# A table of token slots and eight fixed first blocks for the routed expert layer of a two-layer decoder

**Profile.** One profiled execution on the slowest core, in us unless ns is written; L12 is line 12 of the kernel. 1 busy time (PEld: TensorE's weight loads), 2 busy tenths in 40 slices (PEclk: granted clock), 3 DMA queues, 4 the chain that ended last, 5 costly groups with the idle time before them and its releaser, 6 DMA issues.

```text
span 1546.5 us, 23343 instructions
## 1 busy us (share of the span) xinstructions
PE 1332.0 (86%) x9071; PEld 1125.5 (73%) x9071; DVE 1060.6 (69%) x1729; ACT 570.7 (37%) x1171; POOL 815.4 (53%) x762
## 2 busy tenths in 40 slices
PE   6996999999989989978888999986865499999990
PEld 6985788778868868865666666665653399999990
DVE  4655766776576576634477777877774488888886
ACT  3666211211111121113344444443432366666652
POOL 4343766556656566623133244344533678888852
PEclk9997999999999999989899999998876699999995
DMA  5100333223223322210333044144210656666625
GB/s 169 37 20 2 113 96 116 82 83 95 82 82 98 92 82 82 89 40 23 114 115 107 16 122 102 48 94 122 83 35 15 237 192 228 231 221 213 208 72 163
DMA packets 58044, 163.23 MB, mean 106 GB/s; under 512 B 10598, under 2 KB 26185, under 8 KB 50000
## 3 DMA queue, kind: packets, MB, share of 16 engines
q1 hardware_dynamic: 45760, 100.13, 22.2%
q0 software_dynamic: 12176, 61.63, 11.3%
HBM read 136.47 MB, written 27.08 MB: 106 GB/s over the span
## 4 chain that ended last, share of the span: by engine, by line
PE 62%; DVE 19%; issue 6%; ACT 5%; DMA 5%; SPq 2%; POOL 2%; ACTq 0%; POOLq 0%; DVEq 0%
PE bank L388 14%; PE bank L390 13%; PE bank L389 13%; PE bank L1210 9%; PE bank L396 5%; DVE topE L1714 2%; DVE shiftE L1723 2%; PE bank L1052 2%; DVE hid_hi L1589 2%; SPq L717 2%; DMA split_qk<-qk_lo 2%; DVE hf L1605 2%; PE bank L1128 1%; PE bank L1039 1%; ACT x_tok L436 1%
## 5 line engine op out<-in xcount | busy, mean ns | idle before, releaser
L520 POOL TENSOR_TENSOR wpiece_lo<-wraw,wpiece_hi 128x1024 fp32r<-128x1024 f32 x88 | 216.6, 2461 | 7.4
L1591 DVE TENSOR_TENSOR hid_lo<-hf,hid_hi 128x512 fp32r<-128x512 f32 x96 | 217.2, 2262 | 3.3
L388 PE MATMUL bank<-hid_hi,wpiece_lo 128*128 128x512 f32 x512 | 203.0, 396 | 13.3 <-DVE hid_lo L1591 13.3
L390 PE MATMUL bank<-hid_hi,wpiece_hi 128*128 128x512 f32 x512 | 201.4, 393 | 0.0
L389 PE MATMUL bank<-hid_lo,wpiece_hi 128*128 128x512 f32 x512 | 201.2, 393 | 0.0
L518 POOL TENSOR_SCALAR wpiece_hi<-wraw 128x1024 fp32r<-128x1024 f32 x88 | 95.3, 1083 | 190.7 <-PE bank L390 186.7
L1589 DVE CAST hid_hi<-hf 128x512 fp32r<-128x512 f32 x96 | 75.9, 790 | 128.6 <-ACT hf L1326 127.5
L1326 ACT ACTIVATE hf<-bank,ffn_scales 128x512 f32<-128x512 f32 x64 | 44.2, 690 | 296.6 <-PE bank L390 296.6
L636 POOL TENSOR_SCALAR staging<-staging 128x1024 f32<-128x1024 f32 x64 | 66.6, 1041 | 136.7 <-ACT staging L1411 136.5
L388 PEld LDWEIGHTS bank<-hid_hi,wpiece_lo 128*128 128x128 f32 x512 | 97.4, 190 | 38.7 <-DVE hid_lo L1591 18.7
L1411 ACT ACTIVATE staging<-bank 128x512 f32<-128x512 f32 x128 | 70.0, 596 | 117.4 <-PE bank L1128 82.2
(11 more groups left out here) (337 smaller groups left out, 3694.7 us busy)
## 6 DMA issues: line engine op xcount, KB each, us to landing
wraw<-in_C_w SPq DMA_DIRECT2D x88, 512.0 KB, 3.5
split_qk<-qk_hi SPq DMA_DIRECT2D x64, 128.0 KB, 2.4
split_qk<-qk_lo SPq DMA_DIRECT2D x64, 128.0 KB, 2.4
xt_lo<-split_qk SPq DMA_DIRECT2D x8, 1024.0 KB, 5.7
xt_hi<-split_qk SPq DMA_DIRECT2D x8, 1024.0 KB, 7.9
yc<-y_rows SPq DMA_DIRECT2D x16, 256.0 KB, 6.2
ctx_raw<-in_ctxT SPq DMA_DIRECT2D x16, 192.0 KB, 4.1
xraw<-in_xT SPq DMA_DIRECT2D x8, 256.0 KB, 3.3
```

The lines of the kernel that those rows point to most:

```text
L388: pe.e.matmul(o, sl, mh, start=start and i == 0, stop=False)
L390: made = pe.e.matmul(o, sh, mh, start=False, stop=stop and i == n - 1)
L520: pool.e.tensor_tensor(pair[1], raw, f(pair[0]), ALU.subtract).then_inc(done, 1)
L1591: dve.e.tensor_tensor(lo[:, o, :], hf[o % 2][:, :], f(hi[:, o, :]), ALU.subtract).then_inc(s_hid, 1)
```

**Old kernel.**

| what | value |
|---|---|
| time, median of 3 runs | 1553.85 us (1551.19 to 1558.5) |
| profiled execution | 1548.51 us, span 1546.5 us |
| granted TensorE clock, mean | 0.93 |
| TensorE matmul / weight load busy | 86% / 73% |
| VectorE / ScalarE / GpSimd busy | 69% / 37% / 53% |
| DMA | 163.23 MB, mean 106 GB/s |
| last batch's slots known, first expert product | 1194.8 us, 1221.5 us |
| expert stage at full rate | from about 1256 us to about 1500 us |

**Reference program.**

```python
# layer 0: attention with a small convolution (A), cross similarity (B), gated FFN of ternary weights (C)
# layer 1: linear attention (D), cross attention with 16 heads (E), experts (F), last layer norm (G)
p    = softmax(x @ gate_w)                 # (2048 tokens, 8 experts)
w, e = top2(p); w = w / w.sum()            # two shares and two experts per token
h    = gelu(x @ w1[e] + b1[e])             # 256 -> 1024
y    = h @ w2[e] + b2[e]                   # 1024 -> 256
out  = layernorm(x + w_0 * y_0 + w_1 * y_1)
```

**Modification.**

- A new DRAM table `x_slots` has a row of 256 numbers for every slot. In each batch GpSimd scatters the rows of x into it, one indirect transfer for each of the two 128-token halves and each of the two experts, so four more per batch; the scatters of the codes move one step later. `x_rows` stays. The first 256 rows of each expert are filled with zeros early in the program.
- The first 8 of the 23 blocks are the first 256 slots of experts 0 to 7, whatever the counts; 15 further blocks are placed by the counts as before. The first eight read weights and rows of x by plain transfers on the SyncE queue. The weights of blocks 0 and 1 are loaded before the last batch of stage E ends.
- The code table is read in two parts, and the codes of the blocks are put in order at the start of block 1 instead of ahead of block 0.
- VectorE splits the first weights before it works out the counts, and ScalarE loads the Gelu table at the last batch's gate. Buffers are declared in another order, and some semaphores are shared.

```diff
-NBK = (TOPK * B * S - NE) // BT + NE
+NMORE = (TOPK * B * S - NE) // BT
+NBK = NE + NMORE
+CODES_AT = (1, 0)
...
-        items.append((e + 13, 5, "EFIN", (b,), (0, 1, 2, 4, 4, 5, 7, 8)))
+        items.append((e + 13, 5, "EFIN", (b,), (0, 1, 2, 4, 4, 5, 7, 8, 9)))
...
+        x_slots = nc.dram_tensor("x_slots", (NE * B * S, D), F32, kind="Internal").ap()
...
+        def first_rows(i):
+            return x_slots[i * B * S:i * B * S + BT, :].rearrange("(t p) d -> p t d", p=P)
...
# GpSimd
                     elif step == 7:
                         if b < B - 1:
                             add_seen(pool, b)
-                        pool.wait_ge(w_empty, 16)
+                        pool.wait_ge(w_empty, 16 * (1 + NE))
                         pool.wait_ge(s_slot, b + 1)
+                        pool.wait_ge(s_x["E"], b + 1)
+                        for t in range(TT):
+                            for j in range(TOPK):
+                                pool.e.indirect_dma_start(
+                                    x_slots, bass.IndirectOffsetOnAxis(ap=slot[b % 2][:, t, j:j + 1], axis=0),
+                                    x_tok[:, b * TT + t, :], None).then_inc(w_slots, 16)
+                    elif step == 8:
                         for t in range(TT):
                             for j in range(TOPK):
                                 pool.e.indirect_dma_start(
...
-            pool.wait_ge(s_frow, 1)
-            for i in range(2):
-                pool.wait_ge(w_codes[i], 16 * 4 * (B // 2))
-            gather(block_codes[:, :], slot_codes.rearrange("(r s) one -> r (s one)", s=BT), row_i[0:NBK, 0:1], l_bc)
-            gather_weights(0)
-            gather_x(0)
-            for j in (1, 2):
-                gather_weights(j)
-                gather_x(j)
             for n in range(AHEAD):
                 split_w(n)
             for name, step, (j, q) in FS:
                 n = j * NQ + q
                 if step == 0:
-                    if q == 2 and j + 3 < NBK:
+                    if (j, q) == (0, 1):
+                        pool.wait_ge(s_frow, 1)
+                        for i in range(2):
+                            pool.wait_ge(w_codes[i], 16 * 4 * (B // 2))
+                        gather(block_codes[1][:, :], slot_codes.rearrange("(r s) one -> r (s one)", s=BT), row_i[0:NMORE, 0:1], l_bc)
+                    if q == 2 and NE <= j + 3 < NBK:
                         gather_weights(j + 3)
                         gather_x(j + 3)
...
# SyncE
+                    for i in range(NE):
+                        load(first_rows(i), zeros[:, None, :].to_broadcast([P, BR, D]), w_empty)
...
+            def first_weights(j):
+                rows = slice(j * P, (j + 1) * P)
+                if j >= 4:
+                    old = use["F", "h", j - 4, NQ - 1]
+                    sp.wait_ge(old.drained, old.done)
+                load(w1raw[j % 4][:, :], a["F_w1"][rows], l_first[j % 4])
+                if j >= 4:
+                    old = use["F", "y", j - 4]
+                    sp.wait_ge(old.drained, old.done)
+                load(w2raw[j % 4][:, :], a["F_w2"][rows], l_first[j % 4])
+            def first_x(j):
+                if j >= 4:
+                    old = use["F", "x", j - 4]
+                    sp.wait_ge(old.filled, old.full)
+                load(xg[j % 4][:, :, :], first_rows(j), l_rows[j % 4])
...
                 elif name == "EPRE" and step < 3:
                     stack_heads(b, step - 1)
+                    if (b, step) == (B - 1, 2):
+                        last = use["D", "o", b]
+                        sp.wait_ge(last.drained, last.done)
+                        for j in range(2):
+                            first_weights(j)
...
+            sp.wait_ge(s_slot, B)
+            sp.wait_ge(w_slots, 16 * 4 * B)
+            first_x(0)
+            first_x(1)
+            for j in range(2, NE):
+                if j == 4:
+                    for i in range(2):
+                        sp.wait_ge(w_codes[i], 16 * 4 * (B // 2))
+                    load(block_codes[0][:, :], slot_codes[0:NE * B * S].rearrange("(e s) one -> e (s one)", e=NE)[:, 0:BT], l_codes)
+                first_weights(j)
+                first_x(j)
...
# TensorE
-            u = use["F", "i"]
-            pe.wait_ge(s_codes, 1)
-            pe.wait_ge(u.drained, u.turn)
-            transposes(pe, [(u.ap[:, t * NBK:(t + 1) * NBK], block_codes_f[:, t * P:(t + 1) * P]) for t in range(BR)]).then_inc(u.filled, 1)
...
+                    if (j, q) == CODES_AT:
+                        u = use["F", "i"]
+                        pe.wait_ge(s_codes, 2)
+                        pe.wait_ge(u.drained, u.turn)
+                        transposes(pe, [(u.ap[:, t * NBK + k * NE:t * NBK + (NBK if k else NE)], block_codes_f[k][:, t * P:(t + 1) * P])
+                                        for t in range(BR) for k in range(2)]).then_inc(u.filled, 1)
...
# ScalarE
+                        if b == B - 1:
+                            act.e.activation(top_e[0][:, :], minus_half[:, :], ACT.Gelu)
```

More of the change, by code:

```diff
@@ L171, in bank_order @@
             out += [((name[0], key, *args), upper)] if key else []
-    out += [(("F", "n"), low), (("F", "i"), low), (("F", "x", 0), low)]
+    out += [(("F", "n"), low), (("F", "x", 0), low)]
     for name, step, (j, q) in FS:
+        if (step, j, q) == (0, *CODES_AT):
+            out.append((("F", "i"), low))
         if step == 0 and q == NQ - 2 and j + 1 < NBK:
@@ L330, in build @@
         aw = ring(4, lambda i: sbp(f"aw{i}", [P, 2, 3 * P]))
+        acc, ctok2, cT2, rin2 = {}, {}, {}, {}
+        for k in "DE":
+            acc[k], ctok2[k], rin2[k] = sbp(f"acc_{k}", [P, 2, S]), sbp(f"ctxtok_{k}", [P, TT, D]), sbp(f"rin_{k}", [P, NH])
+            cT2[k] = [sbp(f"ctxT_{k}_{n}", [P, KC, S], F32R) for n in ("hi", "lo")]
+        xe = [sbp(f"xe_{n}", [P, KC, S], F32R) for n in ("hi", "lo")]
+        v_e = ring(2, lambda i: sbp(f"v_e{i}", [P, TT, NH, 32]))
+        eq, ek = hilo("eq", [P, KC, D], part, "right"), hilo("ek", [CK, 2, D], part, "right")
+        ev, eo = hilo("ev", [CK, 2, D], part, "right"), hilo("eo", [P, KC, D], part, "right")
+        ebq, ebk = sbp("ebq", [P, KC]), sbp("ebk", [P, KC])
+        ebv, ebo = sbp("ebv", [P, D]), sbp("ebo", [P, D])
         qk_raw, qk_hi, qk_lo = sbp("qk_raw", [P, KC, S]), sbp("qk_hi", [P, KC, S], F32R), sbp("qk_lo", [P, KC, S], F32R)
@@ L353, in build @@
         s_seen, s_slot = sem("r_seen"), sem("r_slot")
+        w_slots = sem("w_slots")
         w_rows, w_codes = ring(2, lambda i: sem(f"w_rows{i}")), ring(2, lambda i: sem(f"w_codes{i}"))
         sbf = lambda name, shape, dt=F32: sb(name, shape, dt, fpart, "right")
-        w1raw, w2raw = ring(4, lambda i: sbf(f"w1raw{i}", [P, W1C])), ring(4, lambda i: sbf(f"w2raw{i}", [P, W2C]))
-        w1 = ring(4, lambda i: hilo(f"w1{i}", [P, KC, PAIR * P], fpart, "right"))
-        w2 = ring(6, lambda i: hilo(f"w2{i}", [P, PAIR, D], fpart, "right"))
+        w1raw, w2raw, w1, w2 = [], [], [], []
+        for i in range(6):
+            if i < 4:
+                w1raw.append(sbf(f"w1raw{i}", [P, W1C]))
+                w2raw.append(sbf(f"w2raw{i}", [P, W2C]))
+                w1.append(hilo(f"w1{i}", [P, KC, PAIR * P], fpart, "right"))
+            w2.append(hilo(f"w2{i}", [P, PAIR, D], fpart, "right"))
         xg = ring(4, lambda i: sbf(f"xg{i}", [P, BR, D]))
@@ L377, in build @@
         w_y = ring(3, lambda i: sem(f"w_y{i}"))
-        l_yc = ring(B, lambda i: sem(f"l_yc{i}"))
+        l_yc = [*((x, 64) for x in (*l_xt, *l_x)), *((x, 128) for x in l_ctx), (l_stage[0], 64), (l_stage[1], 80)]
+        l_first, l_rows, l_codes = ring(4, lambda i: sem(f"l_first{i}")), ring(4, lambda i: sem(f"l_rows{i}")), sem("l_codes")
         s_frow, s_fw, s_codes, s_slots, s_tok = (sem(f"f_{n}") for n in ("row", "w", "codes", "slots", "tok"))
@@ L508, in add_seen, with x_landed @@
             line.e.tensor_tensor(seen[:, :], f(seen[:, :]), f(both[b % 2][:, 1, :]), ALU.add).then_inc(s_seen, 1)
+        def first_rows(i):
+            return x_slots[i * B * S:i * B * S + BT, :].rearrange("(t p) d -> p t d", p=P)
+        def x_landed(line, j):
+            if j < NE:
+                line.wait_ge(l_rows[j % 4], 16 * (j // 4 + 1))
+            else:
+                line.wait_ge(l_xg[j % 4], 16 * BR * ((j - NE) // 4 + 1))
         def w1_cols(j, q):
@@ L659, in gather_weights @@
                 pool.wait_ge(s_fw, 1)
[L660 to L667, removed]
+                old = use["F", "h", j - 4, NQ - 1]
+                pool.wait_ge(old.drained, old.done)
+                gather(w1raw[j % 4][:, :], a["F_w1"], wrow_i[:, j - NE:j - NE + 1], l_w1[j % 4])
+                old = use["F", "y", j - 4]
+                pool.wait_ge(old.drained, old.done)
+                gather(w2raw[j % 4][:, :], a["F_w2"], wrow_i[:, j - NE:j - NE + 1], l_w2[j % 4])
             def gather_x(j):
@@ L672, in gather_x @@
```

(74 more changed lines are left out.)

49 lines of the change are left out of this document (23 added, 26 removed).

**Forecast.** The prediction took TensorE to bound most of the expert stage (49.62 of 50 us busy), so only the passage, start and stage E change: -8.5 - 3.5 + 7 + 1.5 = -3.5 us, giving 1550.5 us, range 1542 to 1561.

**After the run.** Change in run time: +0.36%.

| | before | after |
|---|---|---|
| time, median of 42 runs each | 1551.65 us (1541.05 to 1566.49) | 1557.27 us (1547.96 to 1567.28) |
| ratio after to before | | 1.0036, 95% interval 1.0021 to 1.0052 |
| profiled execution | 1548.51 us, span 1546.5 us | 1557.42 us, span 1555.6 us |

The change makes the kernel slower by 5.6 us. The forecast of 1550.5 us, a gain of 3.5 us on the 1553.85 us of the page before, has the wrong sign. One execution differs from the next of the same kernel by some 5 us, so a stretch of a single trace is taken as evidence only where several kernels agree on it.

The account below looks back on a forecast made before the run.

Parts of the forecast that it names:

- The passage into the expert stage: Between stage E and the expert stage: one plain 256 KB load replaces two gathers, rows there near 1210.5, 8.5 us saved.
- The 3.5 us for a fuller start: Start of the expert stage: two blocks' weights loaded and split early, Gelu table in place, 3 to 4 us gained.
- the codes' wait: At block 1: codes' load queues behind two blocks' weights; 1 to 2 us lost, together with all earlier batches' scatters.
- GpSimd's queue: Stage E: four more scatters a batch ahead of norm powers cost 7 us for the last two batches, 1 to 2 earlier.
- The strongest way to slower: 28 added scatters delay batches 0 to 6 by about 1.5 us more each, codes stall block 1 by 3 us: 1564 us.

**Why the prediction was wrong.**

**The main cause: eight stores of zeros that the sum had no term for.** The prediction looked at the end of the attention stages and the start of the expert stage, and left out what the change puts into the first 50 us. There it puts eight stores, 2 MB together, on the SyncE queue just ahead of the last batch's input load. Issuing them takes the queue 5.05 us; the load is issued at 52.81 us instead of 46.20, GpSimd waits 9.9 us for it instead of 4.8, and the last norm of stage B comes at 159.9 us instead of 152.2. TensorE is the limit of the stage that follows (busy 509.54 of the 540 us from 160 to 700 in the kernel before), and nothing makes it up: the last norm of C is 7.1 us later too. In the trace of the change the chain that ended last runs through this load (52.81 us, 4.36 us until it lands). So it does in all three kernels that have the stores early, and in none of the eight that have not. With nothing but these stores moved into stage C, the changed kernel took 1554.61 us against 1556.78 us of the kernel before: ratio 0.9982 (0.9956 to 1.0007), where the change as made has 1.0036 (1.0021 to 1.0052). With the stores alone, the kernel before took 1.0026 (0.9996 to 1.0056). Over eleven traces the last norm of B stands at 159.3 us on average in the three kernels with early stores and at 153.5 us in the other eight, the last norm of C at 685.7 and 679.5. With the scatters of batches 0 to 6 left out on both sides, moving the stores took the kernel from 1560.43 to 1551.38 us, timed together (1.0029 and 0.9970). So the stores cost about 6 us by the traces, more than the whole measured loss of 5.6 us. A second kernel with late stores had a ratio of 1.0015 (0.9982 to 1.0047), so that with the stores out of the way the change is about even with the kernel before, and not clearly faster.

**The end of the program was not looked at.** In the trace the change ends with five us in which no engine computes and no DMA moves (0.00 busy everywhere from 1550 to 1555 us): GpSimd's closing DRAIN takes 9.9 us and not 4.7. That is 5.2 us that the prediction did not have, and it was not to be read from the trace before. It is tied to the fixed blocks: in the kernel before, with only weights and rows of eight blocks read by plain transfers, the DRAIN is 9.89 us; with 28 scatters added or with the zero stores added it stays 4.66 us. What makes the DRAIN longer is not settled. Each kernel has a single trace, so it is not shown either that the DRAIN has this length in its other executions: the two traces differ by 9.1 us, the medians by 5.6.

**The passage into the expert stage, put at -8.5 us, was right and even low.** Between the last slots and the first product 26.8 us became 16.1, -10.7 us, and 16.3 to 16.8 us in the four other kernels that scatter the last batch's rows and read them by a plain load. Two errors in it go opposite ways, so that the total is nearer than its parts. The forecast let the scatters land as late as the codes' had, 7.17 us after the last was issued; the last scatter of x was issued at 1213.7 us and the load that waited for all of them at 1216.19, 2.5 us later. And the rows were there at 1222.8, 6.6 us after their load was issued and not 3.6 to 4.9; the weights of two more blocks were queued right behind them, which is the likely reason but was not tried.

**The 3.5 us for a fuller start were wrong.** From the first product to the transposes of block 3 it takes 34.3 us after the change and 34.2 before, and 37.1 to 38.7 us in the four other kernels with the fixed blocks and a scatter. TensorE stayed at the 1.2 GHz level up to 1230 us (granted clock 0.50), as before up to 1225, after a stretch without work from 1209 to 1223. And the codes came late: the last code scatter landed after 12.07 us and the small load of the codes took 10.28 us, both beside the weights of two blocks (1028 and 1152 KB each), and TensorE stood still for 2.8 us at the start of block 1 until they were there; in the four other kernels it was 3.8 to 5.4 us. The prediction had the codes' wait in its sum with 1 to 2 us for several things together. With this wait taken out of the stretch, an estimate, the start gained 0.4 to 2.7 us in the five kernels and not 3 to 4. The Trainium skill, page "DMA: Bandwidth & Descriptors", section "Issuing engines are not separate DMA queues", says that transfers started by sync, scalar and gpsimd run on the same 16 DMA engines and interleave. The trace agrees: the code scatter, on GpSimd's own queue, took 12.07 us with the DMA engines 0.95 busy (1220 to 1230 us), and 7.17 us before the change with them 0.01 busy (1198 to 1206 us).

**GpSimd's queue, put at +7 us and 1 to 2 us for all earlier batches, was right in its place, and in size only on the last stretch.** The norm powers of batches 6 and 7 (GpSimd's step of the layer norm) start directly behind the code scatters, at 1171.74 and 1197.72 us. From the last reload of q and k to the last slots it took 71.8 us before and 80.8 after. With the 28 scatters of batches 0 to 6 alone in the kernel before it took 80.6 us, and with them taken out of the change 67.9. What the prediction did not see is that the rest of stages D and E moves the other way: from the end of stage C to that reload it took 443.9 us before and 437.9 with the scatters added, 442.3 in the change and 453.2 without them. So the scatters cost less than the tail shows. Timed, adding them gave 1.0038 (1.0014 to 1.0061), and taking them out changed the ratio from 1.0036 to 1.0029 (0.9996 to 1.0062). Some 2 to 7 us fit both; why the earlier part gets shorter was not tried.

From the end of C to the last slots the change took 7.4 us more, beside 8.5 forecast. That is not the scatters alone: the stretch takes 515.7 to 520.4 us in four kernels built on the one before that have no scatter of x, 518.5 with the 28 scatters alone added, 517.7 to 522.6 in the three changed kernels without these 28, and 523.1 to 526.9 in the three with them; one trace each. What else in the change lengthens it was not tried.

**The sum.** The forecast had -8.5 for the passage, -3.5 for the start, +7 and +1.5 for GpSimd's queue and the codes. In this pair of traces the passage gave -10.7, the start with the codes' wait about 0, and the stretch up to the last slots +7.4. That gives -3.3 us, next to the forecast's own -3.5, but partly by luck: the passage was better, the start worse, and the +7.4 has more than the scatters in it. What turned it into a loss lies outside the stretch it looked at: +7.7 us in the first stages and +5.2 us at the very end. The strongest way to slower that it named (scatters delaying every batch, codes stalling block 1 by 3 us) happened in part, with 2.8 us at block 1, and was not the reason.

**What to carry to other kernels.**

Put every line of a diff on the path, also the ones that only prepare something: a store that no one needs for 850 us is free only if nothing urgent stands behind it in its in-order queue. Here 5 us of issue time ahead of one load cost about 6 us at the end, and the same stores at a slack place brought the change from 1.0036 to 0.9982, and in a second kernel to 1.0015. When a change adds issues to an engine, look at who stands behind them in program order, and count what the same engine's slack takes back elsewhere before believing the tail of one trace.

**What the runs showed of the hardware that was not expected.**

- GpSimd's closing DRAIN had the same length to 0.01 us in kernels of one kind: 4.66 us in three kernels with 46 and 46 software gathers in the expert stage, 9.89 us in six with 30 and 30, 9.56 us in one of that kind with a gather that signals another semaphore, and 3.2 us in one with 30 and 46. It does not go with the total number of indirect transfers: adding or leaving out 28 scatters changed nothing. The cause is open.
- Issuing eight plain stores of 256 KB from one tile of 256 zeros per partition, each read twice, took SyncE 5.05 us, about 0.63 us each. The Trainium skill, page "DMA: Bandwidth & Descriptors", section "Issuing engines are not separate DMA queues", calls the sequencer's time to start a transfer usually small beside the transfer. One issue by itself agrees: 0.63 us, where the input load behind them took 4.36 us to land. The eight in a row were 5 of the 6.6 us by which that load was issued later.
- One indirect scatter took GpSimd 0.96 us and 0.30 us of issue, whether a row had 4 bytes (codes) or 1 KB (rows of x). The gathers of weights, with rows of about 8 KB, took it 0.98 to 1.00 us in the median.
